# Where ScalarE rounds the next pair's w1 in the expert stage of a gated cross-attention and mixture-of-experts block

**Profile.** How to read it: one execution, slowest core, us unless ns; L and a number is a source line. 1 busy time by engine, 2 the same in 40 slices (tenths; PEclk the granted TensorE clock), 3 DMA queues, 4 the chain that set the end, 5 groups by cost and what they waited for, 6 DMA issues and landing times. The chain is left out here.

```text
span 2968.9 us, 47653 instructions
## 1 busy us (share of the span) xinstructions
PE 2868.9 (97%) x14553; PEld 2416.3 (81%) x14553; DVE 1850.8 (62%) x3546; ACT 1548.0 (52%) x4091; POOL 1339.4 (45%) x1268
## 2 busy tenths in 40 slices
PE   7899999999999999999984999999999999999998
PEld 6788888888888888888873888888888888888886
DVE  5567676776677766777754475554647465565733
ACT  4555555555555555555533555555555555555553
POOL 2433333333333333333324746565574756556552
PEclk9999999999999999999996999999999999999999
DMA  7211021111211111111102333333333334233322
GB/s 274 60 58 57 26 76 61 42 57 33 68 61 42 57 58 47 57 42 57 43 29 79 114 107 121 106 110 102 121 113 107 124 109 127 89 123 99 121 75 71
DMA packets 166129, 246.58 MB, mean 83 GB/s; under 512 B 37241, under 2 KB 82529, under 8 KB 165911
## 3 DMA queue, kind: packets, MB, share of 16 engines
q1 hardware_dynamic: 148631, 197.09, 20.9%
q0 software_dynamic: 17408, 48.48, 5.4%
HBM read 186.69 MB, written 60.75 MB: 83 GB/s over the span
## 5 line engine op out<-in xcount | busy, mean ns | idle before, releaser
L1212 POOL TENSOR_TENSOR probs<-exp_scores,inv_sums 128x512 f32<-128x512 f32 (+1 forms) x512 | 349.6, 705 | 820.0 <-PE psum L665 462.5
L32 PE MATMUL psum<-wh,hT 128*128 128x512 f32 x3072 | 714.9, 390 | 0.0
L32 PEld LDWEIGHTS psum<-wh,hT 128*128 128x128 f32 x3072 | 574.5, 188 | 118.9
L32 PE MATMUL psum<-xb,wa 128*128 128x512 f32 x2688 | 625.7, 391 | 16.6 <-POOL xb L1852 9.9
L32 PEld LDWEIGHTS psum<-xb,wa 128*128 128x128 f32 x2688 | 504.5, 188 | 127.7 <-ACT p_copy L1549 11.6
L859 ACT ACTIVATE exp_scores<-psum,neg_max 128x154 f32<-128x154 f32 x1024 | 384.2, 392 | 77.3 <-DVE neg_max L966 75.0
L32 PE MATMUL psum<-wo,attnT 128*128 128x512 f32 x1536 | 414.3, 405 | 1.7 <-DVE attnT L948 1.4
L32 PE MATMUL psum<-xT,wq 128*128 128x512 f32 x1536 | 382.5, 397 | 7.2 <-PEq L105 5.8
L32 PEld LDWEIGHTS psum<-xT,wq 128*128 128x128 f32 x1536 | 288.1, 189 | 76.0 <-issue 6.0
L32 PEld LDWEIGHTS psum<-wo,attnT 128*128 128x128 f32 x1536 | 271.1, 189 | 47.9 <-DVE attnT L948 1.8
L32 PE MATMUL psum<-probsT,values 128*128 128x512 f32 x1152 | 280.8, 397 | 0.3 <-DVE xT L948 0.2
(11 more groups left out here) (186 smaller groups left out, 4088.8 us busy)
## 6 DMA issues: line engine op xcount, KB each, us to landing
w_raw<-in_L_ffn_w_dram SPq DMA_DIRECT2D x256, 256.0 KB, 2.8
x_in<-in_L_ffn_w_dram SPq DMA_DIRECT2D x64, 512.0 KB, 4.3
x_in<-in_x_dram SPq DMA_DIRECT2D x16, 1024.0 KB, 5.1
partial<-in_x_dram SPq DMA_DIRECT2D x64, 256.0 KB, 2.7
x_dram<-x SPq DMA_DIRECT2D x16, 1024.0 KB, 5.1
out_dram<-x SPq DMA_DIRECT2D x16, 1024.0 KB, 7.1
keys_dram<-stage SPq DMA_DIRECT2D x4, 1232.0 KB, 7.1
keys<-keys_dram SPq DMA_DIRECT2D x32, 154.0 KB, 3.1
```

The costliest lines, as they stand in the source:

```text
L32: ins = pe.matmul(out, stationary(s), moving(m), start=first and n == 0, stop=last and n == len(PASSES) - 1, skip_group_check=added)
L1212: ins = pool.tensor_tensor(probs[:, cols].rearrange("p (h n) -> p h n", n=wide)[:, :, 0:n], exp_scores[:, u % 2, :, first:first + n], inv_ ...
```

**Starting point.**

| | before |
|---|---|
| median of 3 runs | 2972.83 us (2967.12 to 2975.3) |
| profiled execution | 2970.58 us, span 2968.9 us, granted clock 0.988 |
| TensorE busy | 2868.9 us (97%) |
| VectorE, ScalarE, GpSimd busy | 62%, 52%, 45% |
| high parts of one pair (ScalarE) | 0.62 + 0.41 + 1.06 us |
| low parts of one pair (GpSimd) | 1.30 + 0.74 + 2.41 us |

**Reference program.**

```python
x = x + tanh(g_xattn) * cross_attention(layernorm(x), ctx_768)     # x: (4, 2048, 512)
# mixture of experts: T = 8192 tokens, D = 512, E = 8 experts, F = 2048, C = 1024 slots for each expert
logits = layernorm(x) @ router_w
expert_idx, gate = argmax and maximum of softmax(logits)
expert_in = tokens put into (E, C, D) by expert and position
hidden = gelu(einsum('ecd,edf->ecf', expert_in, w1))
expert_out = einsum('ecf,efd->ecd', hidden, w2)
x = x + tanh(g_ffn) * (expert_out[expert_idx, pos] * gate * keep)
```

**Patch.** In the loop of an expert, the high parts of pairs 4 to 7 stood at the head of ScalarE's list for a turn, ahead of the two w2 parts and of the copies of the pair that runs. Now they stand behind the three copies, where those of pairs 2 and 3 stand already. Pairs 0 and 1 of the next expert stay where they are. No instruction is added or left out, and no other engine's list changes.

```diff
@@ up_results(e, p), ScalarE
             act.wait_ge(x_step, 4 * n + 2)
             after(act, c12_ready, n)
             act.activation(u2_copy[:, :], psum[:, X_BANK, :], ACT.Copy).then_inc(copied, 1)
-            if p in (1, 2):
+            if 0 < p < PAIRS - 1:
                 w1_hi(e, p + 1)
             act.wait_ge(c12_ready, n + 1)
@@ expert(e, more), ScalarE
             for p in range(PAIRS):
-                if 1 < p < PAIRS - 2:
-                    w1_hi(e, p + 2)
-                elif p + 2 == PAIRS and more:
+                if p + 2 == PAIRS and more:
                     w1_hi(e + 1, 0)
                 w2_hi_part(e, 2 * p + 2)
                 w2_hi_part(e, 2 * p + 3)
```

**Forecast.** The prediction took TensorE to bound the kernel inside the experts. Waits of 11.6 us x 0.85 gave 9.8 us saved, with nothing much taken back: 2972.8 - 9.8 = 2963 us, range 2956 to 2971.

**After the run.** Run time stayed within half a per cent, up by 0.14%.

| | before | after |
|---|---|---|
| median of 20 runs | 2972.35 us (2966.28 to 2975.3) | 2975.53 us (2970.4 to 2981.42) |
| ratio, 95% interval | | 1.0014 (1.0007 to 1.002) |
| span of the profiled execution | 2968.9 us | 2975.6 us |
| VectorE busy | 1850.8 us (62%) | 1919.8 us (65%) |
| ScalarE, GpSimd busy | 1548.0, 1339.4 us | 1549.7, 1334.8 us |

The change costs 0.14%, a little but clear of the scatter. (The two profiled executions lie 6.7 us apart: 3.2 us of that in the expert stage, the rest ahead of the first expert's second up stage, where the two kernels are alike.) Both executions have 47653 instructions, 3546 of them on VectorE, and yet VectorE is busy for 69 us more. Those are the same instructions lasting longer; no list of waits shows that.

What follows compares the result with a forecast made beforehand.

Steps and rivals of the forecast that it cites:

- The old waits would go: Expert stage, weight loads waiting for ScalarE's late first copy: 11.6 us of waits go, worth 9.8 us over eight experts.
- I expect no new wait to take much back: Expert stage after the move: no new wait was expected to take back much of the 9.8 us saved.
- The other pairs should stand alike: GpSimd's low parts of the other moved pairs have slack like pair 3's, which end 3.6 us before its up stage.
- The source of the old wait: Loop 2, ScalarE stands 3.77 us for VectorE's block sums, said to come behind index copies and first statistics; TensorE waits 1.16 us.
- The way to slower that was named: Gathers hold GpSimd; TensorE waits 1.5 us for low parts in two pairs of seven experts: 21 us, 2984 us, chance 0.05.

**Why the prediction was wrong.**

In short: an expert's w1 is worked through in eight pairs of blocks, and for each pair TensorE has one up stage. A turn is one pass of the loop over the pairs. For every pair ScalarE rounds the high parts, GpSimd makes the low parts (what the rounding left over), and TensorE waits within the up stage for ScalarE's first copy out of PSUM.

The main cause: in the seven experts that prepare a next one, the change makes GpSimd's low parts of two w2 chunks run at the same time as VectorE's normalise of the next expert's tokens. The two normalise instructions then take 3.03 us in place of 1.00 us and a small one before them 0.45 in place of 0.17 us. So the block sums behind them come 2.31 us later, and ScalarE, which still keeps the next expert's first high parts at the head of its list, waits for them ahead of the first copy of pair 7, the last of the expert. That costs 13.0 us in all, where the old waits had cost 9.8 us: 3.2 us slower, as measured (2975.53 against 2972.35 us). With those two GpSimd instructions cut to 2 columns, and order and waits kept, the normalise took 0.99 us, and the kernel 2961.74 us against 2970.89 us for the kernel before, timed beside it.

- **The old waits would go: right.** The prediction put what TensorE lost to late first copies at 9.8 us. By the lengths of all up stages it was 9.8 us, about 1.04 us in pair 3 of eight experts and 0.2 us in pair 4 of seven. In the changed kernel neither pair waits, and with the overlap gone the kernel is 9.2 us faster than before (2961.74 against 2970.89 us).
- **"I expect no new wait to take much back": the step that failed.** A new wait of 1.98 us in pair 7, 1.86 us of it lost, came in seven experts: 13.0 us. The prediction had put this term at next to nothing. 9.8 less 13.0 is 3.2 us slower, and 3.2 us were measured.
- **"The other pairs should stand alike": the reasoning behind that step.** The prediction looked at pair 3, whose high parts already stood behind the copies and whose last low part ended 3.6 us before its up stage. That pair's slack of 3.6 us was slack of GpSimd against TensorE, and that held: no up stage waits for low parts in the changed kernel. What was not asked is what else runs when GpSimd's work comes 3 to 6 us later in a turn. In the turns that prepare pairs 2 and 3 VectorE has no normalise; in turns 3 to 6 it has. In turns 3 and 4 the stretch is harmless, since VectorE idles about 4 us after the sums and ScalarE wants them only behind the third copy. The sums of turn 5 are the ones that ScalarE still asks for early, at the head of turn 6.
- **The source of the old wait was named wrongly.** The prediction put the wait in pair 3 down to index copies on VectorE ahead of the block sums for pair 4. Those copies stand one turn later, ahead of the sums for pair 5, and go with the 0.2 us of pair 4. Ahead of the sums for pair 4 stood two stretched VectorE steps: low parts of the Gelu results in 2.48 us (1.29 us elsewhere) and the first sum in 1.51 us (0.42 us elsewhere), while GpSimd took 3.46 us for two low parts of w2 that take 2.54 us elsewhere. The pairs that had been moved earlier were already paying in the kernel before, with the next pair's first copy; the change carried the same kind of payment on from pair 3 to pair 7. Timelines of VectorE and of GpSimd before, third expert:

```profile
1986.51 2.48 DVE L1746 TENSOR_TENSOR hT<-hidden,hT 128x512 fp32r<-128x512 f32 x2 [1.81 <-ACT hT L1573]
1988.92 1.51 DVE L1702 TENSOR_TENSOR block_sums<-x_in 128x256 f32<-128x256 f32 x1
...
1991.13 0.42 DVE L1707 TENSOR_TENSOR block_sums<-x_in,block_sums 128x256 f32<-128x256 f32 x1
...
2000.61 1.57 DVE L1632 COPY index_out<-slots 128x8 uint32 x1
```

```profile
1986.69 3.46 POOL L1845 TENSOR_TENSOR wh<-w_raw,wh 128x512 fp32r<-128x512 f32 x2
```

- **The way to slower that was named**, GpSimd held up by its gathers, did not happen: the low parts of every pair are ready before their up stage. That the loss of 13.0 us nearly cancelled the saving of 9.8 us, so that the time moved by only 0.14%, is luck.

A reading that would have priced it: in this kernel the weight loads' wait is the time by which the last block sum ends after the up stage has started, since what ScalarE still does before the first copy is done takes about as long (2.6 us) as the 12 weight loads ahead of the wait (2.68 us). Before, pair 3: sums to 1991.55, start 1990.38, wait 1.16 us. Before, pair 7: sums to 2051.18, start 2051.49, no wait, so a spare time of 0.3 us. After, pair 7: sums to 2057.03, start 2055.03, wait 1.98 us. A spare time of 0.3 us was all that 2.31 us of delay had to use up. The last sum and the up stage of pair 7 before, then the last sum after:

```profile
2050.75 0.43 DVE L1707 TENSOR_TENSOR block_sums<-x_in,block_sums 128x256 f32<-128x256 f32 x1
2051.49 9.48 PEld L32 LDWEIGHTS psum<-xb,wa 128*128 128x128 f32 x42
```

```profile
2056.60 0.43 DVE L1705 TENSOR_TENSOR block_sums<-x_in,block_sums 128x256 f32<-128x256 f32 x1
```

**What to carry to other kernels.**

Before moving work in one engine's list, ask which third engine it releases, and lay that engine's new times beside whatever runs then: here ScalarE's move shifted GpSimd, and GpSimd stretched VectorE. An overlap of this kind shows as longer instructions and not as waits, so compare busy time and mean duration at an equal number of instructions (1850.8 to 1919.8 us on VectorE). That growth is a warning and not a price: with the two GpSimd instructions shortened VectorE was still busy for 1904.0 us, and that kernel was the fastest. And where several like pieces are moved and one stays, price the one that stays by its spare time, here 0.3 us.

**What the runs showed of the hardware.**

VectorE and GpSimd hold each other up on some work in SBUF. One normalise instruction (128x512, float32, SBUF to SBUF, a tensor_scalar) took 536 to 546 ns in all 64 cases of the kernel before; in the kernel after the median of the 64 is 1509 ns and the longest 1600 ns, with GpSimd's tensor_tensor of 1.3 to 1.5 us each beside it. In turn 5 of the third expert after, GpSimd's two end at 2052.64 and 2054.07, and the two of VectorE beside them 0.28 and 0.29 us later, at 2052.92 and 2054.36: each was held until the GpSimd instruction had ended. GpSimd lost little here, 2.73 in place of 2.54 us. A GpSimd instruction on 2 columns beside it cost next to nothing (0.99 us for two). Not every VectorE instruction is held: two of its statistics instructions took 1.27 us beside GpSimd's low parts of w1 (from 2049.26 after) and 1.28 us with GpSimd idle (from 2015.81 before).

The Trainium skill, "SBUF — State Buffer", section "Who interferes with whom", says that a VectorE instruction in a two-port mode, tensor_scalar among those that can enter one, contends with GpSimd, and that whichever comes first holds the shared ports for the whole instruction while the other is fully blocked. The trace agrees for the normalise, which ran 1.51 to 1.60 us and ended just after GpSimd's instruction each time; which of the two came first it does not settle, as the first of each start within 0.02 us. The same section says that a VectorE instruction with two SBUF inputs contends with a GpSimd instruction that reads SBUF. Here too the traces agree: the low parts of the Gelu results, a tensor_tensor on two SBUF operands, took 2.48 us for two beside GpSimd and 1.28 us without its low parts of w2, and GpSimd 3.46 in place of 2.54 us.
